# Bias blocks copied ahead of the last loads, 32-row openings from the second sequence on, the mask's product on GpSimd, and a second DMA queue

## What was changed

- ScalarE issues five DMAs (second copy of table and bucket, identity, the first two weights); SyncE issues x[1] and ctx[0] right behind x[0].
- SyncE issues the bias_rows copies after x[4:8], and the bias_q_rows copies after the mask; the last weights, w_down and ctx[1:8] come behind those.
- Full openings are kept for maxima of sequences 0 and 1 in self-attention (0 to 2 before), for transposed scores of sequence 0 (0 and 1 before).
- The mask's last product (seen times mask, 128 x 1024) moves from VectorE to GpSimd; VectorE computes mask - 1 in the first step and has one 128 x 8 step more.
- The order of steps on each engine is changed in many places. At the start TensorE transposes x[0], ctx[0] and x[1] ahead of the bias transposes, and VectorE copies the last bias bank ahead of the q/k bias.

```diff
 # SyncE
+            sp.dma_start(table_sb[0:BUCKETS, :], table).then_inc(sem("table_in"), 16)
+            sp.dma_start(bucket_sb[0:BUCKETS, :], c_bucket).then_inc(sem("table_in"), 16)
             sp.dma_start(xt[:, 0, :], x[0]).then_inc(sem("x0_in"), 16)
-            sp.dma_start(ident[:, :], c_ident).then_inc(sem("ident_in"), 16)
-            load_weight(0)
+            sp.dma_start(xt[:, 1, :], x[1]).then_inc(sem("x1_in"), 16)
+            sp.dma_start(ctxt[:, 0, :], ctx[0]).then_inc(sem("ctx0_in"), 16)
...
             sp.dma_start(xt[:, 4:N, :], x[4:N].rearrange("b p d -> p b d")).then_inc(sem("x4_in"), 16)
-            (tails, load_weight(4), load_weight(5), mlp[DOWN], mask, ctx[1:N])
             sp.wait_ge(sem("bias_act"), len(BIAS_BANK) // 2)
             sp.wait_ge(sem("bias_dve"), len(BIAS_BANK) // 2)
             spread_rows(..., "bias_rows_in")
+            (tails, load_weight(4), mask)
             sp.wait_ge(sem("biasq"), NB)
             spread_rows(..., "bias_q_rows_in")
-            sp.wait_ge(sem("mask_steps"), 4)
+            (load_weight(5), mlp[DOWN], ctx[1:N])
+            sp.wait_ge(sem("maskb_ready"), 1)
 # ScalarE
+            nc.scalar.dma_start(table_sb[P // 2:P // 2 + BUCKETS, :], table).then_inc(sem("table_in_low"), 16)
+            nc.scalar.dma_start(bucket_sb[P // 2:P // 2 + BUCKETS, :], c_bucket).then_inc(sem("table_in_low"), 16)
+            nc.scalar.dma_start(ident[:, :], c_ident).then_inc(sem("ident_in"), 16)
+            load_weight(n=0)
+            load_weight(n=1)
             take_bias(0)
             take_bias(2)
 # GpSimd
+            def mask_once():
+                maskf = maskt[:, :, :].bitcast(F32)
+                pool.wait_ge(sem("mask_steps"), 4)
+                pool.wait_ge(sem("w1_lo"), 1)
+                nc.gpsimd.tensor_tensor(maskb, maskf, seenm[:, :].unsqueeze(2).to_broadcast([P, N, P]), ALU.mult)\
+                    .then_inc(sem("maskb_ready"), 1)
 # VectorE
-                nc.vector.scalar_tensor_tensor(maskb, maskf, -1.0, seenm[:, :].unsqueeze(2).to_broadcast([P, N, P]),
-                                               ALU.add, ALU.mult).then_inc(sem("mask_steps"), 1)
 # TensorE
-                if b < (3 if s == "L" else 1):
+                if b < (2 if s == "L" else 1):
...
-                if b < (2 if s == "A" else 1):
+                if b < 1:
...
             bias_products(4)
+            bias_products(6)
             L_xnT(0)
-            bias_products(6)
+            A_ctxT(0)
+            L_xnT(1)
             transpose_bias(0)
...
             L_xnT(3)
             L_q(2)
+            L_v(2)
+            A_proj(0)
             open_maxima_L(2, 0)
-            A_proj(0)
             open_maxima_L(2, 1)
-            L_v(2)
             maxima_L(2)
```

More of the change, by code:

```diff
@@ L362, in _ @@
             sp.dma_start(xt[:, 4:N, :], x[4:N].rearrange("b p d -> p b d")).then_inc(sem("x4_in"), 16)
[L363 to L376, removed]
             sp.wait_ge(sem("bias_act"), len(BIAS_BANK) // 2)
@@ L380, in _ @@
                         lambda rows, p: biasT[rows, :, HB * p:HB * (p + 1), :].rearrange("s x h t -> s x (h t)"), "bias_rows_in")
+            for a, src in enumerate((w_gate, w_up)):
+                sp.dma_start(mlp[TAILS][:, a * D:(a + 1) * D], src[FULL * P:FF]).then_inc(sem(f"mlp_in{TAILS}"), 16)
+            load_weight(4)
+            sp.dma_start(maskt[:, :, :], mask.rearrange("b p s -> p b s")).then_inc(sem("mask_in"), 16)
             sp.wait_ge(sem("biasq"), NB)
@@ L383, in _ @@
                         lambda rows, p: bias_q[rows, HB * p:HB * (p + 1), :].rearrange("q h s -> q (h s)"), "bias_q_rows_in")
-            sp.wait_ge(sem("mask_steps"), 4)
+            load_weight(5)
+            sp.dma_start(mlp[DOWN][:, :].rearrange("p (m f) -> p m f", m=KT),
+                         w_down.rearrange("(m p) f -> p m f", p=P)).then_inc(sem(f"mlp_in{DOWN}"), 16)
+            sp.dma_start(ctxt[:, 1:N, :], ctx[1:N].rearrange("b p d -> p b d")).then_inc(sem("ctx_in"), 16)
+            sp.wait_ge(sem("maskb_ready"), 1)
             sp.wait_ge(sem("w0_lo"), 1)
@@ L539, in _ @@
             low_A(0)
+            mask_once()
             nmA(0)
@@ L560, in _ @@
             nmA(2)
-            rsqrt_C(0)
-            scale_x(0)
             round_x(0, 0)
             rsqrt_A(2)
+            round_x(0, 1)
+            rsqrt_C(0)
+            rsqrt_L(6)
+            scale_x(0)
+            low_A(3)
             low_C(1)
-            rsqrt_L(6)
-            round_x(0, 1)
+            round_x(0, 2)
             nmC(1)
-            round_x(0, 2)
-            low_A(3)
+            nmA(3)
             round_x(1, 0)
-            nmA(3)
+            round_x(1, 1)
             rsqrt_A(3)
-            round_x(1, 1)
             rsqrt_C(1)
+            low_A(4)
             scale_x(1)
@@ L578, in _ @@
             rsqrt_L(7)
-            low_A(4)
+            nmA(4)
+            rsqrt_A(4)
             round_h(0, 0)
-            nmA(4)
+            low_C(2)
             round_h(0, 1)
             round_h(0, 2)
-            low_C(2)
-            rsqrt_A(4)
             nmC(2)
@@ L592, in _ @@
             round_h(1, 0)
-            low_A(5)
             low_C(3)
+            nmC(3)
             round_h(1, 1)
             round_h(1, 2)
-            nmC(3)
+            low_A(5)
             rsqrt_C(3)
-            nmA(5)
             round_x(3, 0)
-            rsqrt_A(5)
             scale_x(3)
             round_x(3, 1)
+            round_x(3, 2)
+            nmA(5)
+            rsqrt_A(5)
             low_C(4)
-            round_x(3, 2)
             round_h(2, 0)
@@ L609, in _ @@
             low_A(6)
+            nmA(6)
+            rsqrt_A(6)
             round_x(4, 0)
+            rsqrt_C(4)
             round_x(4, 1)
-            nmA(6)
             round_h(2, 2)
-            rsqrt_A(6)
             low_A(7)
-            rsqrt_C(4)
             scale_x(4)
+            round_x(4, 2)
+            low_C(5)
             nmA(7)
-            round_x(4, 2)
+            nmC(5)
+            rsqrt_A(7)
             round_h(3, 0)
-            low_C(5)
-            rsqrt_A(7)
+            rsqrt_C(5)
+            round_x(5, 0)
+            scale_x(5)
             round_h(3, 1)
[L624 to L628, removed]
             round_x(5, 1)
             round_x(5, 2)
+            round_h(3, 2)
             low_C(6)
@@ L652, in _, with load_weight @@
         def _(act):
+            def load_weight(n):
+                s, w, src = ATTENTION_WEIGHTS[n]
+                nc.scalar.dma_start(raw[s, w][:, :, :], src.rearrange("(k p) n -> p k n", p=P)).then_inc(sem(f"in_{w}_{s}"), 16)
             def take_bias(b):
@@ L921, in _ @@
             L_mT(0)
+            normalise_L(2)
             L_q(1)
-            normalise_L(2)
-            B_k(0)
+            bp_once()
             exps_A(0, 0)
@@ L945, in _ @@
             weight_leading(5)
-            B_v(0)
+            take_piece(0)
+            L_k(3)
+            L_mT(2)
             sqA(0)
-            L_k(3)
-            take_piece(0)
-            L_mT(2)
             A_attT(1)
-            normalise_A(0)
             exps_A(2, 0)
             exps_A(2, 1)
+            normalise_A(0)
             L_v(3)
@@ L973, in _ @@
             exps_B(0, 3)
+            L_xnT(4)
             take_piece(2)
+            B_v(1)
             normalise_L(5)
-            B_v(1)
             magnitude_batch(DOWN)
+            L_mT(3)
             normalise_A(1)
-            L_mT(3)
-            take_piece(3)
             L_k(4)
+            A_ctxT(2)
             C_attT(0)
+            exps_A(3, 0)
             B_yT(1)
-            exps_A(3, 0)
             exps_A(3, 1)
@@ L988, in _ @@
             B_q(1)
-            A_ctxT(2)
+            L_xnT(5)
             L_q(4)
-            L_xnT(5)
-            sqC(0)
+            take_piece(3)
+            centre_x(0)
+            B_mT(1)
             take_piece(4)
-            B_mT(1)
-            centre_x(0)
             exps_B(1, 0)
@@ L1001, in _ @@
             B_k(2)
+            L_v(4)
+            B_v(2)
             sqA(2)
-            A_ctxT(3)
-            A_attT(3)
-            B_v(2)
-            L_v(4)
-            C_attT(1)
-            take_piece(6)
-            L_v(5)
-            normalise_A(2)
-            take_piece(7)
-            L_mT(4)
-            take_piece(8)
-            centre_x(1)
-            exps_A(4, 0)
+            L_v(5)
+            take_piece(6)
+            sqC(0)
+            A_attT(3)
+            normalise_A(2)
+            L_mT(4)
+            take_piece(7)
+            take_piece(8)
+            C_attT(1)
+            B_yT(2)
+            exps_A(4, 0)
+            A_ctxT(3)
             exps_A(4, 1)
             exps_A(4, 2)
+            centre_x(1)
             exps_A(4, 3)
-            B_yT(2)
+            B_q(2)
             C_xqT(0)
-            sqC(1)
-            B_q(2)
             sqA(3)
-            tanh_chunk(0, 0)
             L_q(5)
             normalise_L(6)
```

(346 more changed lines are left out.)

166 lines of the change are left out of this document (75 added, 91 removed), and 29 rows, old and new, of the table USES.

## What the kernel has to compute

```python
x = x + self_attention(layernorm(x))       # rel_bias[h, t, s] by bucket of t - s, causal, bias on qkv and projection
x = x + cross_attention(layernorm(x), ctx) # scores = where(mask == 0, -1e9, q k / 4), softmax
x = x + ffn(layernorm(x))                  # 256 -> 704 -> 256, silu(gate) * up
# ffn: activations and weights are rounded to FP4 in blocks of 16, with scale max|block| / 6
```

## Baseline

| | |
|---|---|
| median of 3 runs | 215.82 us (215.59 to 217.31) |
| the profiled execution: time, span | 216.13 us, 214.3 us |
| granted TensorE clock of the cores | 0.987 to 1.000 |
| TensorE busy, 0 to 36 us | 22.70 of 36 us |
| TensorE busy, 36 to 180 us | 142.57 of 144 us |
| TensorE busy, 180 to 215 us | 25.74 of 35 us |
| VectorE busy, 24 to 60 us | 34.18 of 36 us |
| VectorE, whole span | 184.1 us (86%) |
| GpSimd, whole span | 123.0 us (57%) |

### Its profile

One profiled execution on the slowest core, in us unless ns is written; L12 is line 12 of the kernel. 1 busy time (PEld: TensorE's weight loads), 2 busy tenths in 40 slices (PEclk: granted clock), 3 DMA queues, 4 the chain that ended last, 5 costly groups with the idle time before them and its releaser, 6 DMA issues.

```text
span 214.3 us, 7615 instructions; the slowest of 8 cores (212.8 to 214.3 us)
## 1 busy us (share of the span) xinstructions
PE 191.0 (89%) x3038; PEld 132.3 (62%) x3038; DVE 184.1 (86%) x395; ACT 148.9 (69%) x346; POOL 123.0 (57%) x195
## 2 busy tenths in 40 slices
PE   0549879999999999999999999999999999869962
PEld 0447445777766676567578667766876756435741
DVE  1496988999996998999599989979989999997893
ACT  2558998879799678689666838876794877546420
POOL 3134696299979946372825282766558547875400
PEclk9999999999999999999999999999999999987998
DMA  3889997223420000000000000000000000000001
GB/s 48 179 195 347 298 263 156 58 52 70 97 56 3 3 3 5 3 0 5 3 0 3 28 3 5 3 0 3 3 29 26 5 0 3 24 3 0 24 24 50
DMA packets 15433, 11.15 MB, mean 52 GB/s; under 512 B 6371, under 2 KB 14628, under 8 KB 15398
## 3 DMA queue, kind: packets, MB, share of 16 engines
q1 hardware_dynamic: 15398, 10.67, 19.4%
HBM read 6.99 MB, written 1.05 MB: 38 GB/s over the span
## 4 chain that ended last, share of the span: by engine, by line
PE 54%; DVE 25%; ACT 9%; issue 6%; POOL 3%; DMA 2%; SPq 1%; ACTq 0%; POOLq 0%; DVEq 0%
PE work L1861 7%; PE work L1841 4%; PE work L1712 4%; PE work L1736 4%; PE score L1826 4%; PE work L1885 3%; PE work L1865 3%; PE work L1693 3%; ACT probs L771 2%; DVE negmax_A L1296 2%; PE work L1717 2%; PE work L1871 2%; PE work L1740 2%; PE score L1807 2%; DVE negmax_B L1296 2%
## 5 line engine op out<-in xcount | busy, mean ns | idle before, releaser
L771 ACT ACTIVATE probs<-score 128x512 f32<-128x512 f32 x64 | 34.0, 603 | 4.8 <-PE score L1826 4.6
L1861 PE MATMUL work<-wgu,biasT 128*128 128x512 f16 (+1 forms) x84 | 20.1, 362 | 0.6 <-ACT biasT L719 0.5
L449 POOL TENSOR_TENSOR mlp<-mlp 128x704 f32<-128x704 f32 x7 | 11.7, 1676 | 14.9 <-ACT mlp L700 14.9
L1296 DVE TENSOR_REDUCE negmax_A<-score 128x8 bf16<-128x1024 f32 x16 | 18.9, 1215 | 0.5 <-PE score L1784 0.5
L1296 DVE TENSOR_REDUCE negmax_B<-score 128x8 bf16<-128x1024 f32 x16 | 18.8, 1213 | 0.3 <-PE score L1784 0.3
L1885 PE MATMUL work<-wd,bias_q 128*128 128x256 f16 x96 | 13.0, 289 | 2.9 <-ACT bias_q L719 2.9
L719 ACT ACTIVATE bias_q<-work 128x256 f16<-128x256 f32 (+1 forms) x16 | 7.8, 496 | 9.1 <-PE work L1871 8.9
L449 POOL TENSOR_TENSOR biasT<-biasT 128x256 f32<-128x256 f32 x7 | 5.1, 730 | 15.4 <-DVE biasT L1234 15.4
L1885 PEld LDWEIGHTS work<-wd,bias_q 128*128 128x128 f16 x96 | 9.4, 102 | 5.9 <-issue 3.5
L1861 PEld LDWEIGHTS work<-wgu,biasT 128*128 128x128 f16 x84 | 7.4, 98 | 7.3 <-issue 1.3
L452 POOL TENSOR_TENSOR mlp<-mlp 128x704 f32<-128x704 f32 x7 | 11.7, 1678 | 0.1
(11 more groups left out here) (248 smaller groups left out, 613.7 us busy)
## 6 DMA issues: line engine op xcount, KB each, us to landing
bias_rows<-biasT SPq DMA_DIRECT2D x16, 64.0 KB, 3.6
raw_qk<-raw_v_A SPq DMA_DIRECT2D x16, 64.0 KB, 2.1
out<-outt SPq DMA_DIRECT2D x8, 128.0 KB, 1.7
ctxt<-ctx SPq DMA_DIRECT2D x1, 896.0 KB, 14.4
mlp<-w_down SPq DMA_DIRECT2D x1, 704.0 KB, 9.1
mlp<-w_gate SPq DMA_DIRECT2D x1, 640.0 KB, 9.5
mlp<-w_up SPq DMA_DIRECT2D x1, 640.0 KB, 11.8
raw_qk<-wqk_a SPq DMA_DIRECT2D x1, 512.0 KB, 5.9
```

Source lines behind the costliest of these rows:

```text
L449: nc.gpsimd.tensor_tensor(y, y, c, ALU.add).then_inc(sem(f"{name}_up"), 1)
L771: nc.scalar.activation(probs[:, k % SLOTS, :], score[p], ACT.Exp).then_inc(sem("probs"), 1)
L1296: nc.vector.tensor_reduce(negmax[OF[s]][b % 2][:, 2 * pair:2 * pair + 2, 0:HB], two.rearrange("p (b h t) -> p b h t", b=2, h=HB), AX_X, AL ...
L1861: nc.tensor.matmul(out2, xqT[b % 2][:, 0, k, :], wgu[:, wx, k, :, c0:c1], start=(k + wx == 0), stop=False)
```

## Expected

From 36 to 180 us TensorE was taken as the bound, so only earlier idle time or later TensorE work counts. 215.8 - 2.5 (start) - 1.6 (TensorE work) + 1.5 (new wait) = 213.2 us, range 210.0 to 217.0.

## Timing with the edit

New time over old: 1.0286, so slower.

| | before | changed |
|---|---|---|
| median | 216.32 us | 222.73 us (221.66 to 223.26, 4 runs) |
| ratio | | 1.0286, 95% interval 1.0241 to 1.0331 |
| profiled execution: time, span | 216.13, 214.3 us | 222.23, 220.4 us |
| spans of the eight cores | 212.8 to 214.3 us | 214.2 to 220.4 us |
| TensorE, VectorE busy, whole span | 191.0, 184.1 us | 190.7, 184.8 us |

The kernel became slower by 2.9%, while TensorE and VectorE were busy for nearly the same time as before. The cores, which agreed within 1.5 us before, now differ by 6.

A forecast was written before the change was run, and what follows sets the result against it.

The forecast's parts named there:

- w_down and ctx arrive behind it, late but about when they are used.: Loads SyncE issues behind the bias_q_rows copies: expected late but about in time for their use, with no term in the sum.
- a weight: A weight load that SyncE issues between the two sets of copies, with the tails and the mask; given no term.
- The wait for the copies of bias_q, charged with 1.5 us.: Self-attention, maxima of sequence 2: needs all sixteen copies, last issued near 40 us, wanted near 37; 1.5 us added.
- The start, 2.5 us.: Start of the kernel: two queues and the bias copy moved forward put sequence 0 ahead by 2.5 us.
- TensorE's work, 1.6 us.: Block openings in self-attention: 0.6 us saved for maxima of sequence 2, about 1 for transposed scores of sequence 1.
- The mask's product: One operation on 1,024 columns leaves VectorE in its full stretch (24 to 60 us); nothing more counted for it.
- The other side.: Slow case: bias_q copies land near 43 us, TensorE stands 5 us, late ctx adds; 217.5 us; slower by over 1%: 0.16.
- the start alone: Favourable case: the gain at the kernel's start with no wait for the copies, giving 211.7 us.

## Looking back

### Why the prediction was wrong

The prediction was 213.2 us (210.0 to 217.0), faster by 1.2%; measured were 222.73 us, slower by 2.9%. The main cause is the place of the loads behind the copies in SyncE's order. With all loads put back ahead of the copies, and the full openings that this needs, the changed kernel took 215.13 us, 0.9% below the kernel before, although it kept the new orders of the steps and the mask's product on GpSimd. The kernel before with nothing but the new DMA order took 224.50 us, 3.6% above it.

- **"w_down and ctx arrive behind it, late but about when they are used."** This step, which put the late loads at nothing in the sum, failed, and it decided the sign. A set of 16 small copies took SyncE 10.6 to 13.9 us to issue on the eight cores, and the loads behind it were not issued meanwhile: the share of the DMA engines between 24 and 36 us was 59%, where it had been 96%. On the slowest core ctx was issued at 42.1 us instead of 20.5 and landed at 51.0. TensorE first used it at 51.4 us before, but in the new order of steps it comes to it earlier: at 45.6 us on core 3, which waited 5.50 us, and near 48 us on the slowest core if it had not stopped before (an estimate from its timeline). That wait is not all of the harm. With this one use put back to its old place, TensorE waited at most 0.2 us for ctx, and the kernel still took 222.57 us: six cores stood for 1.7 to 4.2 us between two matmuls instead, and the one core without either stop had a span of 211.6 us. Another load, wv_b, called "a weight" in the prediction, got no term either: it is issued at 28.3 us between the two sets of copies, and ScalarE, which has other work for TensorE behind it, waits up to 1.25 us for it in the changed kernel. With only the last three loads put ahead of the second set (217.92 us) it waited 3.87 us on the slowest core.
- **What a stop costs.** The sum counted a wait at its own length. On the slowest core TensorE stopped for 3.44 us, and then ran from 50.4 us to about 56 at the level of 1.2 GHz (half of the upper one, 2.4 GHz): the profile grants 0.50 of full speed between 50 and 56 us, and sixteen matmuls take 2.12 us that take 1.09 at the upper level. Half of the 5.6 us in which TensorE was busy there, 2.8, is lost too. A first dip of the granted clock, to 0.62 in the mean between 36 and 40 us, followed short idle times (TensorE busy 2.82 of the 4 us before) and cost up to 1.5 us. Together this is 7.7 us, and the way from the transposed scores of sequence 1 to the first ones of cross-attention grew by 7.9 (19.9 us before, 27.8 after). Between these two points TensorE does the same matmuls as before, but for one opening that is 0.4 us shorter; its other idle time grew by 0.6. The Trainium skill, "TensorE: Matmul & The Clock Gate", section "What's actually happening", names the same two levels, an idle one and a busy one; the trace agrees, with granted clocks of 0.50 and 1.00.
- **The stop itself.** On core 3 it is a plain wait for ctx, 5.50 us. On the slowest core it lies in the middle of sixteen equal matmuls, none of which waits for anything. It begins at 46.9 us; the DMA engines were at a share of 1.07 from 46 to 48 us and of 1.29 from 48 to 50 (as the profile adds up the packets' times, which can exceed 1), moving w_down, ctx and the mask's copies. The profile also has the packets of the queues that bring instructions. On all five cores of the changed kernel with this stop, TensorE went on 2.4 to 2.7 us after a 16 KB packet of one of these queues had started (47.7 us on the slowest core, which went on at 50.4); on the three without it that packet had started by 41.4 us. On the eight cores of the kernel before with the new DMA order the same lag is 2.3 to 3.0 us. The Trainium skill, "Runtime: NRT & Kernel Launch", section "Instruction fetch mechanics", states that each engine's sequencer fetches its program in blocks through its own DMA queue while it executes, and that this is "mostly hidden". That reading fits: TensorE had run out of instructions, because their fetch came late behind other DMAs. It is inferred from these records, and no run isolated it. What is shown is that the stop comes with the late loads (on all eight cores of the kernel before with the new DMA order, at another line, for 0.6 to 3.1 us), and that no core has it for more than 0.3 us between 32 and 60 us once every load is ahead of both sets of copies. With wv_b ahead of both sets and the last three loads ahead of the second one (216.83 us), five cores still had it for 0.49 to 1.55 us in the profiled execution, with the DMA engines at a share of 0.13 during the longest. So the DMA engines need not be full while TensorE stands, and moving these four loads alone does not remove the stop on every core.
- **The wait for the copies of bias_q, charged with 1.5 us.** These copies have to land before TensorE can open the maxima of sequence 2 in blocks. The wait was 0.31 us on the slowest core and under 1 us on the others; TensorE itself came to it at 42.0 us on the slowest core, later than before (39.5). Where the last three loads went first and the copies after them, with the block opening kept, it was 2.0 to 6.1 us, and the kernel took 225.82 us. The charge named the right conflict, but took one side of it: either the copies are late or the loads are.
- **The start, 2.5 us.** Two DMA queues and an earlier copy of the last bias bank were to bring sequence 0 forward. It gave 0.6 us by the scores of sequence 1 (36.66 to 36.09 us). The bias transposes began at 13.81 us, as before at 13.77: the copies that they need were done at 9.2 us, but in the new order TensorE transposes x[1] first, and waited 2.92 us for ScalarE. ScalarE itself stood 2.13 us for a weight that landed at 10.9 us, with x[1]'s normalisation behind it. One wait of 3.29 us was removed, and another of nearly the same length stood in its place.
- **TensorE's work, 1.6 us.** The openings became shorter, by about 1.0 us for the transposed scores of sequence 1 (eight full matmuls 0.215 us apart against two groups of 16 block matmuls) and 0.4 for the maxima of sequence 2. But at sequence 1 TensorE then waited 0.55 us for VectorE and 0.57 for ScalarE, so most of that term was not on the path.
- **The mask's product** took 1.90 us on GpSimd instead of 1.23 on VectorE, and no engine waited long for it. It was rightly left out of the sum.
- **The other side.** The slow outcome that the prediction named, 217.5 us, was a wait of 5 us for the bias_q copies and 1 us for the late ctx (its terms add up to 217.7 us, and the 211.7 us called "the start alone" holds the shorter openings too). So the late load was seen, but at 1 us, where the stop and the lower clock behind it cost 6.2 us on the slowest core.

### What to carry to other kernels

Before many small copies are put ahead of a load, multiply their number by the time that one issue takes (0.7 to 0.9 us here) and compare the load's new landing time with its first use, for every load behind them and on every engine: here ScalarE, waiting for a weight, passed its wait on to TensorE. Price a stop of TensorE above its length: behind the one of 3.44 us the half clock cost 2.8 more. And where every core runs the same program, read several cores: the slowest decides, and the same late load can be a wait on one, a stop without a cause on another and next to nothing on a third.

### What the hardware showed unexpectedly

- A copy of 32 partitions within SBUF took SyncE 0.7 to 0.9 us to issue in these two kernels, also when the DMA engines were not full: 16 bias_q copies of 32 KB each took 11.49 us at a DMA share of 0.44, while the load of the 32-row table took 0.41 and one of 896 KB 0.47. Before, with the DMA engines full, that same load of 896 KB took 4.10.
- TensorE stood for up to 3.5 us between two matmuls of one group, at the same place, after the ninth of sixteen, on five cores of the changed kernel (0.45 to 3.5 us), and went on 2.4 to 2.7 us after a packet of an instruction queue had started.
- Spread between the cores: with late loads 214.2 to 220.4 us in one execution, with early ones 210.2 to 213.5, for the same program on every core.
